# A four-layer graph transformer on eight cores: the order of every engine's steps from a table of places in place of a priority rule

**Profile.** One profiled execution on the slowest core, in us unless ns is written; L12 is line 12 of the kernel. 1 busy time (PEld: TensorE's weight loads), 2 busy tenths in 40 slices (PEclk: granted clock), 3 DMA queues, 4 the chain that ended last, 5 costly groups with the idle time before them and its releaser, 6 DMA issues.

```text
span 209.4 us, 5347 instructions; the slowest of 8 cores (207.8 to 209.7 us)
## 1 busy us (share of the span) xinstructions
PE 187.2 (89%) x1808; PEld 135.3 (65%) x1808; DVE 171.1 (82%) x523; ACT 166.3 (79%) x346; POOL 49.3 (24%) x81
## 2 busy tenths in 40 slices
PE   6989999999999999999999989799999787767680
PEld 2436866678787878775488858364977575545450
DVE  6268999999998899994538798978786995899993
ACT  4658899989899898995315496279999998899970
POOL 8007001991121201223003306220031141010021
PEclk9999999999999999999999999999999999988998
DMA  3959999498994000000000000000000000000001
GB/s 101 147 179 128 136 202 263 91 87 169 112 203 71 2 3 2 3 5 0 0 3 0 0 0 5 0 0 5 0 3 14 13 16 0 0 14 3 2 16 38
DMA packets 8458, 10.64 MB, mean 51 GB/s; under 512 B 1296, under 2 KB 7184, under 8 KB 8432
## 3 DMA queue, kind: packets, MB, share of 16 engines
q1 hardware_dynamic: 5712, 7.02, 16.5%
q0 software_dynamic: 2432, 2.89, 10.0%
q10 hardware_dynamic: 288, 0.39, 0.6%
HBM read 10.30 MB, written 2.10 MB: 59 GB/s over the span
## 4 chain that ended last, share of the span: by engine, by line
PE 49%; DVE 18%; ACT 16%; issue 13%; DMA 2%; POOL 0%; POOLq 0%; DVEq 0%; ACTq 0%
PE tr_ps L974 13%; PE acc_ps L987 7%; ACT probs L1251 6%; PE work_ps L1101 5%; PE work_ps L1081 5%; DVE masked L1446 4%; PE scores_ps L1018 4%; ACT masked L1308 4%; PE work_ps L1070 3%; ACT probsT L1256 3%; DVE probsT L1452 2%; DMA xT_s<-xT_in 2%; PE gat_ps L1018 2%; PE work_ps L948 2%; PE work_ps L927 2%
## 5 line engine op out<-in xcount | busy, mean ns | idle before, releaser
L974 PE MATMUL tr_ps<-ident,probs 128*128 128x128 f32 x416 | 63.7, 279 | 8.6 <-ACT probs L1251 7.0
L974 PEld LDWEIGHTS tr_ps<-ident,probs 128*128 128x128 f32 x416 | 47.8, 142 | 24.2 <-ACT probs L1251 14.4
L1256 ACT ACTIVATE probsT<-tr_ps 128x512 f32<-128x512 f32 x74 | 42.6, 593 | 5.4 <-PE tr_ps L974 4.9
L1246 ACT ACTIVATE probs<-masked,negmax 128x512 f32<-128x512 f32 x64 | 44.7, 721 | 2.4 <-DVE negmax L1446 1.8
L1446 DVE CUSTOM_DVE_ANT_0 masked<-scores_ps,bias 128x512 f32<-128x512 f32 x51 | 34.5, 686 | 4.1 <-PE scores_ps L1018 2.5
L858 POOL TENSOR_TENSOR rstd<-mv,half_neg 128x2 f32<-128x2 f32 x16 | 12.7, 794 | 71.9 <-DVE mv L1480 71.8
L1251 ACT ACTIVATE probs<-masked 128x512 f32<-128x512 f32 x40 | 28.6, 717 | 0.2
L1101 PE MATMUL work_ps<-stack,y_parts 128*128 128x512 bf16 x96 | 23.8, 379 | 1.5 <-DVE y_parts L1568 0.5
L1308 ACT ACTIVATE masked<-masked,st 128x513 f32<-128x513 f32 x32 | 21.9, 719 | 0.7 <-DVE masked L1446 0.7
L1452 DVE COPY probsT<-tr_ps 128x512 f32<-128x512 f32 x30 | 20.4, 686 | 0.5 <-PE tr_ps L974 0.4
L865 POOL TENSOR_TENSOR rstd<-mv,half_neg 128x1 f32<-128x1 f32 x16 | 9.2, 574 | 46.7 <-DVE mv L1488 46.7
(11 more groups left out here) (223 smaller groups left out, 332.8 us busy)
## 6 DMA issues: line engine op xcount, KB each, us to landing
stack<-parts_d SPq DMA_DIRECT2D x42, 64.0 KB, 4.2
parts_d<-scratch SPq DMA_DIRECT2D x12, 128.0 KB, 4.1
adj_s<-adj_in POOLq DMA_DIRECT2D x2, 512.0 KB, 11.2
adjT_s<-adjT_in POOLq DMA_DIRECT2D x2, 512.0 KB, 11.5
rest_s<-rest_w_in SPq DMA_DIRECT2D x1, 901.0 KB, 7.7
more_s<-more_w_in SPq DMA_DIRECT2D x1, 578.0 KB, 12.0
x_s<-x_in SPq DMA_DIRECT2D x2, 256.0 KB, 15.1
out<-x_s SPq DMA_DIRECT2D x8, 64.0 KB, 1.6
```

Of the source, the lines that this page charges most:

```text
L974: ins = nc.tensor.transpose(tr[t % 2][:, c * P:(c + 1) * P], probs[:, t % DEEP, c * P:(c + 1) * P], ident[:])
L1246: nc.scalar.activation(probs[:, t % DEEP, :], masked[:, t % DEEP, 0:N], ACT.Exp, bias=negmax[:, t:t + 1], scale=-1.0).then_inc(exp_done, 1)
L1256: nc.scalar.activation(probsT[:, t % TURNED_DEEP], chunks(tr[t % 2]), ACT.Copy).then_inc(evac_act, 1)
```

**Old kernel.**

- measured time, median of 3 runs: 211.61 us (210.87 to 211.66)
- span of the profiled execution, slowest core (core 4): 209.7 us
- spans of the eight cores: 207.8 to 209.7 us
- TensorE busy: 187.2 us (89%)
- VectorE busy: 171.1 us (82%)
- ScalarE busy: 166.3 us (79%)
- GpSimd busy: 49.3 us (24%)
- mean granted TensorE clock, both dies: 0.986

**Computes.**

```python
def layer0(x, adj):    # 8 heads of 16: masked softmax attention, then a feed-forward of 512
    scores = where(allowed, (q * scale) @ k.T, -inf)
    x = layernorm(x + (softmax(scores) @ v) @ Wo.T + bo)
    return layernorm(x + relu(x @ W1.T + b1) @ W2.T + b2)

def layer1(x, adj):    # 4 relations: one 0/1 mask for each value of adj
    return sum(((adj == r + 1) @ x) @ weight[r] for r in range(4)) + bias

def layer2(x, adj):    # one head of graph attention
    Wh = x @ W
    e = leaky_relu(Wh @ a1 + (Wh @ a2).T)
    return softmax(where(adj > 0, e, NEG_INF)) @ Wh

def layer3(x, adj):    # four heads of graph attention
    h = x @ W.T + b
    logits = leaky_relu(l_src + l_dst)
    return softmax(where(adj == 1, logits, NEG_INF)) @ h

x = layernorm(x + layer0(x, adj)); x = layernorm(x + layer1(x, adj))
x = layernorm(x + layer2(x, adj)); x = layernorm(x + layer3(x, adj))
```

**Change tried.** The rule is taken out: the release times, the urgencies and the loop that picks the next step. In its place stand two tables with one entry for each step: a place in hundredths of a microsecond, and a letter for the engine (t TensorE, s ScalarE, v VectorE, g GpSimd). The steps are sorted by place, and each engine runs its own in that order. What the steps do, what they wait for, the buffers and the rings of PSUM banks are the same code. The filler matmuls of TensorE are put in by the same thresholds, from the gaps between places.

```diff
-RELEASE = {("qk", 0): 4.7, ("v", 0): 6.0, ("b3w", 0): 17.0, ("qk", 1): 15.0, ...}
-TO_STACK = 17.0
-SYM_RELEASE = (9.5, 12.5, 15.0, 17.0)
...
-def plan():
...
-    while ready:
-        best = None
-        for step in ready:
...
-            for engine, length in COSTS[step[0]].items():
-                start = max(free_at[engine], release(step))
-                for s in needs[step] + more:
-                    hop = TO_STACK if s == ("qk_lo", 1, 1) else HOP if engine_of[s] != engine else 0.05
-                    start = max(start, done[s] + hop)
...
-                urgency = way_from(step) + URGENCY.get(name, 0.0) + URGENCY.get(f"{name} {b}", 0.0)
-                urgency += HASTE if step[1] == 0 else 0.0
-                key = (round(start / SLACK), -urgency, start + length)
-                if best is None or key < best[0]:
-                    best = key, step, engine, start, length
...
-URGENCY = {
...
-PLANNED, USES = plan()
+def in_order():
+
+    needs = list(all_needs())
+    start = {step: t / 100 for step, t in zip(needs, STARTS)}
+    name = {"t": TENSOR, "s": SCALAR, "v": VECTOR, "g": GPSIMD, "y": "sync"}
+    on = {step: name[e] for step, e in zip(needs, ENGINES)}
+    end = {step: start[step] + COSTS[step[0]][on[step]] for step in needs}
+    order, uses, turned, free_at = [], ([], []), [], 0.0
+    for step in sorted(needs, key=start.get):
         stage, b, n = step
...
+        if on[step] == TENSOR:
+            gap = start[step] - free_at
+            fill = int(gap * WARM_SHARE / WARM_COST)
+            if fill and gap > WARM_GAP and not turned and free_at > 0:
+                order.append((TENSOR, "first_warm", 0, fill))
+            elif fill and gap > WARM_GAP and len(turned) >= 2 and end["evac", turned[-2][1], turned[-2]] + HOP < free_at:
+                order.append((TENSOR, "warm", 0, (len(turned), fill)))
+            free_at = end[step]
+        for ring, opening in enumerate((opens, gat_opens)):
+            use = opening(stage, b, n)
+            if use:
+                uses[ring].append((b, use[0]))
+        if stage in ("turn", "back"):
+            turned.append(n)
+        order.append((on[step], *step))
+    return order, uses
...
+STARTS = [
...
+    10113, 10221, 10271, 10372, 10475, 10206, 10444, 10552, 10602, 10703, 10798, 9034, 8733, 10730, 10836, 11050,
+    11122, 10885, 10938, 10998, 11070, 11192, 11260, 11354, 11556, 11695, 11763, 11832, 11966, 12100, 12390, 11327,
...
+ENGINES = (
+    "ggtvtvtvtvtsvsvtsvsvtststststststvtvvtvtvtvststvststvststvststtvststvstvtvstvtvstststvststvststvstst"
...
+    "gvvsststvgvvsststvgvvsststvgvtstvtstvttttsvsstvvsstvvsstvvsstvtstvgvvsstvvsstvvsstvvsstvtstvgvvsstvv"
+    "sstvvsstvvsstvtstvgvvsstvvsstsvsstsvsstststvgv"
+)
+PLANNED, USES = in_order()
```

More of the change, by code:

```diff
@@ L87 @@
 HOP = 0.2
-RELEASE = {("qk", 0): 4.7, ("v", 0): 6.0, ("b3w", 0): 17.0, ("qk", 1): 15.0, ("v", 1): 15.0, ("adj_sum", 1): 41.0,
-           ("rel_masks", 0): 73.0, ("rel_masks", 1): 82.0, ("load_adjT", 0): 60.0, ("wo", 0): 30.0, ("residual1", 0): 66.0, ("down", 0): 68.0,
-           ("augment", 0): 70.0, ("residual0", 0): 30.0, ("residual0", 1): 34.0}
-TO_STACK = 17.0
-SYM_RELEASE = (9.5, 12.5, 15.0, 17.0)
 WARMING = 7
@@ L332, in summed_in @@
     return ("sum2", b, c) if layer == 2 else ("sum3", b, c)
[L335 to L363, removed]
@@ L366, in plan @@
-def plan():
[L369 to L385, removed]
-        stage, b, n = step
[L388 to L412, removed]
-    while ready:
-        best = None
-        for step in ready:
[L417 to L420, removed]
-            for engine, length in COSTS[step[0]].items():
-                start = max(free_at[engine], release(step))
-                for s in needs[step] + more:
-                    hop = TO_STACK if s == ("qk_lo", 1, 1) else HOP if engine_of[s] != engine else 0.05
-                    start = max(start, done[s] + hop)
-                if engine == VECTOR and step[0] == "evac":
-                    start += SPARED
-                name = name_of(stage, n)
-                urgency = way_from(step) + URGENCY.get(name, 0.0) + URGENCY.get(f"{name} {b}", 0.0)
-                urgency += HASTE if step[1] == 0 else 0.0
-                key = (round(start / SLACK), -urgency, start + length)
-                if best is None or key < best[0]:
-                    best = key, step, engine, start, length
[L434 to L467, removed]
@@ L471 @@
-URGENCY = {
-    "adj_sum": 101, "adj_sum 0": -130.5, "adj_sum 1": 20, "augment": 8, "augment 0": 29.5, "augment 1": 37,
-    "b3w": -44.5, "b3w 0": -122, "b3w 1": -12, "bias0": -33.5, "bias0 0": -23.5, "bias0 1": 65,
-    "block_norm": 99.5, "block_norm 0": -8.5, "block_norm 1": 101.5, "block_rstd": -73, "block_rstd 0": 22,
[25 rows of a table removed]
-    "prep": -92, "prep 0": 71.5, "prep 1": 81, "prep_out": 90.5, "prep_out 0": -41.5, "prep_out 1": 132,
[3 rows of a table removed]
-    "qk_mid": 14, "qk_mid 0": 67, "qk_mid 1": 77.5, "qk_rest": 142, "qk_rest 0": -18.5, "qk_rest 1": 47,
[13 rows of a table removed]
-    "select_out": -47.5, "select_out 0": 31, "select_out 1": 157, "split_hi of half 0": -111,
[11 rows of a table removed]
-    "sums_out 1": -46.5, "sym": 4, "sym 0": 20, "sym 1": 126, "targets": -5.5, "targets 0": -27, "targets 1": -26,
[23 rows of a table removed]
@@ L554 @@
-SPARED = 0
-HASTE = 55
-SLACK = 0.042
-PLANNED, USES = plan()
+def in_order():
[6 more added lines that the diff above has]
+    for step in sorted(needs, key=start.get):
+        stage, b, n = step
+        if on[step] == TENSOR:
[14 more added lines that the diff above has]
+    return order, uses
@@ new lines @@
+STARTS = [
[56 rows of a table added]
+]
+ENGINES = (
+    "ggtvtvtvtvtsvsvtsvsvtststststststvtvvtvtvtvststvststvststvststtvststvstvtvstvtvstststvststvststvstst"
+    "vstvttvststvstvtvststvststtvstvtvststvstvtvstststvstvtvststvststvstvtstvststvstvtvststvststtvststvst"
+    "stvstvtvstststvtstvvvgvgtstststtvvvgvvgvgsvsvtvtstvvvgvgtstststtvvvgvvgvgsvsvvvvvttttttsttttttsttttt"
+    "tvttttttsttvvgvttvvgvvgtstvtststvsststvgvvsststvgvvsststvgvvsststvgvtstvtstvtstststsvsstvvsstvvsstsv"
+    "sstststvgvvsstsvsstvvsstsvsstvtstvgvvsstvvsstsvsstvvsstststvgvvsstsvsstsvsstvvsstvtstvgvggvtsvsvtsvs"
+    "vtvtvststvststvststvstvttvststvststvstvtvstvtstvststvststvststvstvttvststvststvststvstststvststvstst"
+    "vststvststtvststvststvststvstststvstvtvstvtvststvststtvststvstvtvststvstststvtstvvvgvgtstststtvvvgvv"
+    "gvgsvsvtvtstvvvgvgtstststtvvvgvvgvgsvsvvvvvttttttvttttttvttttttvttttttvttvvgvttvvgvvtstvtststvsstvtv"
+    "gvvsststvgvvsststvgvvsststvgvtstvtstvttttsvsstvvsstvvsstvvsstvtstvgvvsstvvsstvvsstvvsstvtstvgvvsstvv"
+    "sstvvsstvvsstvtstvgvvsstvvsstsvsstsvsstststvgv"
+)
```

**Effect.** The kernel now needs 2.3% more time.

The changed kernel takes 216.25 us (median of 4 runs, 215.81 to 216.45) where the kernel before takes 211.57 us: a ratio of 1.0226, 95% interval 1.0203 to 1.0249, or 4.7 us more. The spans of the changed kernel's cores in the profiled execution are 210.6 to 213.8 us, of before 207.8 to 209.7.

What follows compares the result with a forecast made beforehand. ScalarE, working nearly without a break from 139.73 to 202.08 us, sets the end. Fewer evacs 3.0 + earlier layer 2 1.0 - new waits 1.0 = 3.0 us, so 211.6 becomes 208.6 us; range 205.2 to 212.2 us, 8 times in 10.

Steps and rivals of the forecast that it cites:

- New waits of 1.0 us: Mostly in the tail: VectorE takes six more evacs at 0.686 us, 4.1 us; a quarter, 1.0 us, counted as new waits.
- The strongest way to a slower kernel is a full VectorE from 180 to 195 us, 214.5 us: VectorE, 1.2 of 15 us free: all 4.1 us falling there lose 2.9 us, nothing won; chance of slower overall 0.16.
- Six evacs fewer on ScalarE are worth 3.0 us: Layers 2 and 3: ScalarE has 18 evacs instead of 24; a pair takes 1.08 us, so about 3.0 us saved.
- Layer 2 of graph 0 ahead of graph 1's feed-forward is worth 1.0 us: Before the tail: layer 2's first prelu no longer waits until 121.18 us behind much of that feed-forward; estimated gain 1.0 us.

**Why the prediction was wrong.**

The prediction was 208.6 us, 3.0 us faster; the kernel took 216.25 us, 4.7 us slower. The main cause is one entry of the table: it puts the load of graph 0's transposed adjacency, which GpSimd issues, at place 74.27 and the first relation mask made from it at 75.85. In the trace the load is issued at 74.40 us and lands 8.35 us later; VectorE runs its list in order, reaches the mask at 76.1 us and stands idle 6.75 us, and ScalarE and TensorE soon stand with it. With the load alone moved to place 60.00 the kernel goes from 2.26% slower to 0.44% faster than before, which is 5.7 us; with the load alone made late in the kernel before, that kernel becomes 3.2% or 6.8 us slower. Three stretches of the slowest core show where the time goes, in us:

| kernel | start to the first relation mask | from there to the first prelu of layer 3 | from there to the end | span |
|---|---|---|---|---|
| before | 76.05 | 63.68 | 69.97 | 209.7 |
| changed | 82.85 | 62.65 | 68.30 | 213.8 |
| changed, load early | 78.93 | 60.54 | 68.63 | 208.1 |
| changed, load early, ten evacs back on their old engines | 79.38 | 60.55 | 72.47 | 212.4 |
| changed, load late, fillers that keep TensorE's clock up | 84.62 | 60.41 | 68.77 | 213.8 |

Between the changed kernel and the one with the load early, 3.9 us are the later start of the mask, and 2.1 us are the second stretch, in which the changed kernel's TensorE runs at half clock for a time; the third gives 0.3 us back. In the execution with the fillers the load was issued later than in the other, at 76.75 us, and so the mask starts later too.

- **"New waits of 1.0 us": this step failed.** The prediction priced the waits of the new order as a quarter of VectorE's extra evacs, in the tail after 139.7 us. The wait came at 76 us, behind a DMA, and is 6.75 us on the slowest core. The prediction looked at engines only, and had no term for a wait on a DMA. The program showed the risk: the deleted release times let the load start at 60.0 and the first mask at 73.0, 13 us apart, where the table has 74.27 and 75.85, 1.6 us apart. The table of lengths, in both kernels, gives the load 0.9 us on GpSimd. That is about the length of its instruction in the trace, 0.81 us, and not the time until the data are there. The Trainium skill (Perfetto Trace Analysis, section "Summary: the profiler window per engine type") says that the row of a DMA issued by GpSimd ends with the writing of its descriptors and hides the movement of the data; this trace agrees, with 0.81 us in the row and 8.35 us to landing. VectorE's extra work was sized too low as well: the prediction had six evacs, 4.1 us, and the profile shows nine more, as three more, net, of layer 0 moved too, with VectorE busy 6.4 us longer in all.
- **"The strongest way to a slower kernel is a full VectorE from 180 to 195 us, 214.5 us": the wrong danger.** VectorE is busy 13.82 of 15 us there, before 13.78. That engines run in order was the right mechanism; that one step waiting for a DMA stops all behind it was not thought of.
- **"Six evacs fewer on ScalarE are worth 3.0 us": right in direction, and more than that in the new order.** An evac is the copy of a turned attention tile out of PSUM. With the load early, putting the ten changed evacs of layers 2 and 3 back on their old engines, so six more on ScalarE, made the kernel 2.1% or 4.4 us slower. The second stretch of the table stays, 60.55 us beside 60.54, and the third grows from 68.63 to 72.47 us, by 3.8. In 180 to 195 us ScalarE has no idle time in the changed kernel, 15.00 of 15 us. But against the kernel before the third stretch is only 1.3 us shorter, 68.63 against 69.97: with the old engines the new order takes 2.5 us more there, a loss for which the prediction had no more than its 1.0 us of new waits.
- **"Layer 2 of graph 0 ahead of graph 1's feed-forward is worth 1.0 us": the stretch to layer 3 is shorter by more than that.** With the load early the stretch from the first relation mask to the first prelu of layer 3 takes 60.5 us on every core, before 63.7: 3.1 us are won. With the ten evacs back it is 60.55 us too, so the evacs do not make it; which of the moved steps do was not tried. The first prelu of layer 2 starts 36.9 us after the mask, before 45.1, so of 8.2 us of lead 5.1 are lost again on the way to layer 3. Between the two VectorE is the full engine, busy 13.73 of 15 us from 120 to 135 and 13.90 from 135 to 150, with graph 1's norms and relation masks between the steps of graph 0.
- **The half clock of TensorE after the wait is the smaller part of the loss.** On the slowest core the granted clock was 0.50 from 86 to 94 us, after TensorE had stood for 3.96 us. With filler matmuls in that time the clock stayed at full speed on seven of eight cores, and the kernel was still 1.7% slower than before; that is 1.1 us less than without the fillers, and the intervals of the two just overlap. In the traces the second stretch of the table takes 60.4 to 60.6 us on those seven cores and 61.2 to 62.8 us on the cores of the changed kernel, so the clock costs 0.6 to 2.4 us by core, about 2 us on the slowest.

Even with the load early the kernel gains 0.44%, 0.9 us, and not 3.0. By the table, from one profiled execution of each, its two later stretches are 4.5 us shorter than before, and 2.9 us are lost ahead of the first relation mask, a stretch for which the prediction had no term. Its cores differ more: the middle core's span, as the median of ten runs, is 207.3 us where before it is 209.0, 1.7 us less, but the slowest core's is 209.2 where before it is 209.9, and the slowest sets the time. In the profiled execution VectorE starts the first relation mask at 76.4 to 78.9 us, before at 74.6 to 76.1. From there to the end every core takes 129.2 to 129.4 us, before 133.2 to 133.7, so the cores differ by what lies ahead of the mask. Three things show there. VectorE has some 2 us more to do, busy 65.97 us ahead of the mask on the slowest core, before 64.04, which is about what the three more evacs of layer 0 take at 0.686 us. Some cores wait for the transfer of graph 1's queries and keys, near 60 us: the weight loads of the profiled execution wait up to 2.6 us on one core and not at all on another; in the kernel before 0.5 us at most on any core. The core that does not wait (core 2) starts the mask at 78.76 us all the same; its granted clock is 0.94 from 20 to 30 us and 0.89 from 30 to 40, and 1.00 on every other core there, and on all cores before. The wait on the slowest core:

```profile
PEld gat_ps L890 <- DMA stack<-parts_d: 2.2, 1, 2.2
PE gat_ps L890 <- DMA stack<-parts_d: 1.9, 1, 1.9
```

How much of the missing gain each of the three makes was not tried, and stays open.

**What to carry to other kernels.**

When an order of steps is replaced, look first at the steps that only issue a DMA: write down when each is issued, how long the trace says from issue to landing, and which in-order engine comes to the data next; here 1.6 us between the two places stood against 8.4 us. A step whose cost in a plan is its issue time can be put off until it hurts, as nothing in the plan speaks against it. An earlier start upstream is worth only what the full engine downstream can take: here 8.2 us of lead became 3.1 us. Count such a lead from a step that both orders share, here the first relation mask, and not from the start of the kernel: by the clock the first prelu of layer 3 came only 0.3 us earlier (139.47 us against 139.73), as that core started the mask 2.9 us later.

**What was not expected of the hardware.**

The same load took 8.35 us from issue to landing in the changed kernel and some 17 us for the other graph's copy near the start (the DMA engines were then busy with other loads too, a share of 0.99 from 15 to 30 us), and 5.7 to 8.3 us between the cores of one execution, so one price for it would not do, and the slowest core pays the dearest. TensorE's half clock lasted for about ten microseconds, yet it cost 0.6 to 2.4 us by core: with fillers that kept the clock up, TensorE soon stood waiting for VectorE again, 1.91 us on one core, so the speed of TensorE was only a part of the pace there.
